# Cross-attention, second layer: context products in eight bursts a pair in place of five

## What was changed

Two tables change, and nothing else. The 52 units of a pair stand in eight bursts of six or seven, one behind each maxima fill; ScalarE copies the third accumulation out behind the seventh exponents, where it was behind the sixth.

```diff
-UNITS_AFTER = {2: (0, 10), 5: (10, 21), 8: (21, 31), 11: (31, 42), 14: (42, 52)}
-UNIT_OUT_AFTER = {2: 0, 4: 1, 5: 2}
+UNITS_AFTER = {1: (0, 6), 3: (6, 13), 5: (13, 19), 7: (19, 26), 9: (26, 32), 11: (32, 39), 13: (39, 46), 14: (46, 52)}
+UNIT_OUT_AFTER = {2: 0, 4: 1, 6: 2}
```

## The computation

```python
# layer 0
probs = softmax(q @ k.T / sqrt(8))        # per batch and head: 256 x 1593
out_text = probs @ v
# layer 1
probs_t = softmax(q @ k_t.T * 8 ** -0.5)  # per batch and head: 256 x 1597
text_out = probs_t @ v_t
qsem = l2norm(probs_t @ text_ehs)         # the context itself: 1597 x 256
sem = qsem @ l2norm(ip_ehs).T
```

## The kernel as it stood

| | us |
|---|---|
| median of 3 runs | 1524.27 (1521.82 to 1528.31) |
| profiled execution | 1523.51, span 1521.7 |
| PE busy | 1443.0 (95%) |
| DVE busy | 1110.4 (73%) |
| ACT busy | 1073.1 (71%) |
| POOL busy | 176.3 (12%) |
| mean granted clock | 0.974 of 2.4 GHz |

### Its profile

How to read it: one execution, slowest core, us unless ns; L and a number is a source line. 1 busy time by engine, 2 the same in 40 slices (tenths; PEclk the granted TensorE clock), 3 DMA queues, 4 the chain that set the end, 5 groups by cost and what they waited for, 6 DMA issues and landing times. The chain is left out here.

```text
span 1521.7 us, 32200 instructions
## 1 busy us (share of the span) xinstructions
PE 1443.0 (95%) x12784; PEld 895.0 (59%) x12784; DVE 1110.4 (73%) x1571; ACT 1073.1 (71%) x1992; POOL 176.3 (12%) x356
## 2 busy tenths in 40 slices
PE   7788779999999999999999999999999999999998
PEld 4444423333333333577777777777777777777776
DVE  6776588887877877876667777777777777777742
ACT  1555558877877777776677778777777777787762
POOL 6333300001101001000010000000000000000000
PEclk9999969999999999899999999999999999999997
DMA  7576631121211212101001100100010011001000
GB/s 239 172 227 221 180 98 52 52 52 44 64 48 46 65 45 51 41 16 26 22 18 36 28 20 23 27 23 19 25 27 23 17 26 27 24 16 27 7 2 18
DMA packets 76485, 83.45 MB, mean 55 GB/s; under 512 B 18720, under 2 KB 63856, under 8 KB 75824
## 3 DMA queue, kind: packets, MB, share of 16 engines
q1 hardware_dynamic: 76336, 81.40, 18.7%
HBM read 55.25 MB, written 26.09 MB: 53 GB/s over the span
## 5 line engine op out<-in xcount | busy, mean ns | idle before, releaser
L1396 DVE TENSOR_TENSOR whole<-late,whole 128x1024 f16<-128x1024 f32 (+1 forms) x280 | 320.2, 1144 | 101.5 <-ACT whole L1250 98.3
L1136 PE MATMUL ps_v<-eh,whole 128*128 128x269 f16 x1040 | 292.5, 281 | 0.0
L1381 DVE TENSOR_REDUCE mx<-ps_y 128x2 f32<-128x800 f32 (+2 forms) x227 | 223.9, 986 | 93.7 <-PE ps_y L1058 93.3
L1136 PE MATMUL ps_n<-eh,whole 128*128 128x269 f16 x1040 | 291.4, 280 | 0.0
L1250 ACT CAST whole<-late 128x1024 f16<-128x1024 f32 (+1 forms) x280 | 275.5, 984 | 8.9
L1139 PE MATMUL ps_v<-eh,whole 128*128 128x269 f16 x960 | 268.8, 280 | 0.0
L1138 PE MATMUL ps_v<-el,whole 128*128 128x269 f16 x960 | 268.7, 280 | 0.0
L1139 PE MATMUL ps_n<-eh,whole 128*128 128x269 f16 x960 | 268.1, 279 | 0.0
L1138 PE MATMUL ps_n<-el,whole 128*128 128x269 f16 x960 | 267.9, 279 | 0.0
L1381 DVE TENSOR_REDUCE mx<-ps_x 128x2 f32<-128x800 f32 (+2 forms) x198 | 195.5, 987 | 78.8 <-PE ps_x L1058 78.5
L1381 DVE TENSOR_REDUCE mx<-ps_t 128x2 f32<-128x800 f32 (+2 forms) x215 | 211.6, 984 | 32.3 <-PE ps_t L1058 32.1
(11 more groups left out here) (426 smaller groups left out, 2057.6 us busy)
## 6 DMA issues: line engine op xcount, KB each, us to landing
e<-in_c_ctx SPq DMA_DIRECT2D x4, 1664.0 KB, 7.7
kb<-k_parts SPq DMA_DIRECT2D x80, 74.9 KB
kb<-k_parts SPq DMA_DIRECT2D x80, 74.7 KB
ctxT<-in_c_ctxT SPq DMA_DIRECT2D x12, 400.0 KB, 8.1
k_parts<-kp SPq DMA_DIRECT2D x12, 400.0 KB, 4.3
v_cols<-late SPq DMA_DIRECT2D x4, 1170.0 KB, 9.7
vb<-v_cols SPq DMA_DIRECT2D x40, 117.0 KB, 2.1
v_cols<-late SPq DMA_DIRECT2D x4, 1040.0 KB, 12.3
```

The costliest lines, as they stand in the source:

```text
L1136: pe.matmul(ps, hi, eh, start=(t == 0), stop=False)
L1381: nc.vector.tensor_reduce(mx[:, pair % 2, c, :], bank("max", pair, c)[:, :, 0:w], AX.X, ALU.max).then_inc(chunk_max, 1)
L1396: nc.vector.tensor_tensor(pl[s % 2][:, t0:t0 + w, :], ring[:, turn % EXPS, 0:w], ph[s % 2][:, t0:t0 + w, :], ALU.subtract).then_inc(low_do ...
```

## Measured

Change in run time: +1.3%.

The changed kernel takes 1544.76 us (median of 4 runs, 1534.17 to 1548.70), the old one 1523.87: a ratio of 1.0126, 95% interval 1.0106 to 1.0146. Timed once more against it in other runs, it is 1542.75 for 1522.99, ratio 1.0121 (1.0095 to 1.0147). Forecast were 1542.5 us and 1.2%.

What follows compares the result with a forecast made beforehand. TensorE was taken to set the pace, busy throughout. 19.4 + 0.8 - 1.2 - 0.8 = +18.2 us on the profiled 1523.5 gave 1541.7; with the runs' median 0.8 above the profiled one, 1542.5 us, range 1536 to 1551.

Steps and rivals of the forecast that it cites:

- Five or eight borders: Second layer's steps: each group of fills between bursts loses 0.21 us on TensorE; net +0.525 us a step, +19.4 in all.
- The turn's saving: At place 10 the turn comes right behind units, not a maxima fill, so an extra 0.10 us a step goes.
- Waits that go: Six present TensorE waits, three after the square roots, three behind copied-out stages, shrink or vanish; bounds 0 to -2.4 us.
- At the roots: Step after the square roots: second maxima fill some 0.15 us late for 0.41, three times, -0.8 us.
- Behind the stages: Behind stages ScalarE copies out: second exponents, 0.39 us late, no longer wait, three times, -1.2 us.
- + 0.8: Steps 78 and 79: groups of fills go from five to seven, 4 x 0.21 us more.
- No new wait: Second layer: no added TensorE wait for banks or ScalarE, taken as 0; the rival of a new wait (1557 us) had 0.08.
- the bound of +15: Second layer: upper limit in us for new TensorE waits, one of 0.4 us in each step.
- ScalarE's waits for units would go: Accumulator copies: units now end just ahead of ScalarE's copy, so its waits vanish, giving TensorE nothing back.
- Slack of 1.1 us at place 3: Maxima fill at place 3 wants the bank of place 0's exponents at +2.9 us; ScalarE is done at +1.8.
- a spread of 3 us between runs: Allowance for variation between runs, part of the forecast's own range of 1536 to 1551 us.

Runs made afterwards that it cites:

- turn_first2: Old kernel with the turn of the maxima ahead of the maxima fill of place 9, in steps from 41 on alone: 1519.56 us, ratio 0.9979.
- turn_first: Old kernel with the turn of the maxima ahead of the maxima fill of place 9, in both layers' steps: 1544.07 us, ratio 1.0133.
- bursts15: Changed kernel with fifteen bursts of three to five units, one behind every fill: 1596.08 us.
- rows50_f16: Old kernel; from step 41 on fills use f16 context operands on 50 rows each, side by side, the scores not computed: 1525.39 us.
- after_again: The changed kernel itself, unaltered, timed once more in more rounds: 1542.75 us.
- out_early: Changed kernel with the third accumulation copied out behind the sixth exponents, as in the old kernel: 1543.08 us.
- rows128: Old kernel; from step 41 on each fill is two 128-row f16 matmuls out of the context, the scores not computed: 1588.67 us.
- bursts4: Changed kernel with four bursts of 13 units, behind places 2, 6, 10 and 14: 1613.42 us.

## Looking back

### Why the prediction was right, step by step

- **Five or eight borders.** +0.525 us a step was forecast, 22.29 - 21.76 = +0.53 came; 37 x 0.53 = 19.6. The groups have the lengths given: 0.71, 0.81 (0.80) and 0.49 us.
- **The turn's saving** is in this, and turn_first2 got the same 0.10 us by itself. But the reading behind it was wrong: the prediction took the turn for 0.213 us of columns and its group in the earlier trace rows for a border of 0.20. The turn is worth 0.107, so that group has three changes of shape, 0.31 us, and the step of the earlier trace rows some 1.25 us of borders, not 1.15. It went well because the turn's own length stands on both sides of the difference; that part is luck.
- **Waits that go.** At the roots -0.8 was forecast, with 0.15 of 0.41 us left. Some 0.18 are left, in the steps that follow the roots; two lines of the timeline after show it, 0.41 us between fills that take 0.23 elsewhere:

```profile
927.08 0.39 PE L1095 MATMUL ps_t<-qb,kb 50*128 50x256 bf16 x4
927.49 0.34 PE L1058 MATMUL ps_x<-kb,qb 50*128 50x400 bf16 x2
```

  So -0.7. Behind the stages -1.2 was too small. I counted three of the seven stages, 0.39 us each, and the other four had waits too. The list of waits from 620 to 800 us of the kernel before has one of them ("q") at TensorE beside the three, and the others at its weight loads. In the kernel before, the "o" stage:

```profile
668.66 0.33 PE L1058 MATMUL ps_t<-kb,qb 50*128 50x400 bf16 x2
669.09 0.39 PE L1095 MATMUL ps_x<-qb,kb 50*128 50x256 bf16 x4
```

  The second exponents come 0.43 us after the maxima for 0.17, 0.26 late; the "y", "q" and "sc" stages are 0.25, 0.38 and 0.07 late, so the seven come to 2.1. The seven stage steps together grew by 1.5 us, where seven ordinary ones grow by 3.7: -2.2, not -1.2. In the sum: 19.6 + 0.8 - 0.7 - 2.2 = 17.5, which is the layer's measured +17.5; 18.2 was forecast.
- **No new wait** came at TensorE, as taken: the bound of +15 was not touched. That ScalarE's waits for units would go was wrong: they shrank only from 42.4 to 40.5 us over 400 us, since the fourth accumulation's copy waits longer. It cost TensorE nothing. Slack of 1.1 us at place 3 was enough in all but the three root steps.
- **What the sum lacked** is the closing stage, +2.7 us in both profiles of the changed kernel. It stands outside of all I worked out: 17.5 + 2.7 = 20.2, where the medians differ by 20.9 and 19.8 and 18.2 was forecast. So the layer, which the mechanism is about, came out 0.7 us under the forecast and the whole some 2 over. That a median of 1542.75 us lies so close to the 1542.5 forecast is luck; a spread of 3 us between runs was allowed for, and single runs lie up to 14.5 us apart.

### What to carry to other kernels

Where TensorE is busy for 100% of a stretch, take the distances of the starts and subtract the columns: what is left over shows by place, and here it was the change between matmuls on the full array and pairs on its halves. So count the changes of shape in a step. Interleaving finer to feed the other engines costs one such change each way for every new group, and can pay only where TensorE really waits for them; so group matmuls of one shape as far as the free banks allow, and no further. A line moved in a loop must be checked in each phase that runs the loop: the bank that is long free in one is late in the other.

### What was not expected

The closing stage is the same code, 1.2 us behind the last unit in both kernels, yet took 25.23 and 27.89 us. Stretches of 3 us, the old kernel's, then the changed kernel's at the same distance from the last unit:

```profile
1502.00:1505.00 3.00, 2.46 (x12) 2.08 (x13) 2.86 (x12) 2.01 (x10) 0.00 (x0) 0.52 0.03 5
1505.00:1508.00 3.00, 3.00 (x14) 1.96 (x12) 1.79 (x6) 0.80 (x4) 0.00 (x0) 0.91 0.00 0
```

```profile
1524.54:1527.54 3.00, 2.48 (x12) 2.11 (x13) 2.86 (x12) 2.03 (x10) 0.00 (x0) 0.50 0.02 5
1527.54:1530.54 3.00, 3.00 (x10) 1.98 (x8) 1.45 (x5) 0.78 (x4) 0.00 (x0) 0.50 0.00 0
```

In both the granted clock falls to about 0.50 (the 1.2 GHz level) behind a stretch in which TensorE waited for ScalarE and VectorE. In the old kernel it came back to 0.91 for the output products, of which the first eight took 2.02 us; in the changed one it stayed at 0.50, and they took 3.23. The same 25.2 to 25.3 us show in turn_first, turn_first2, bursts15 and rows50_f16, 27.9 in after_again, out_early and rows128, 23.4 in bursts4. All three profiles with the new bursts have the long form, and so has one with the old, so it doesn't belong to the bursts alone; what decides it is open. It is 0.2% of the time, about as much as the turn's place is worth.
